# A graph attention layer: the batch loop written out, the last weight products shared 2 and 2, and the x loads moved to another queue

### What does this kernel compute?

```python
# x: (8, 2048, 256), adj: (8, 2048, 2048); Wq, Wk, Wv, Wo: (256, 256); bo: (256,)
q = split_heads(x @ Wq.T)
k = split_heads(x @ Wk.T)
v = split_heads(x @ Wv.T)
scores = einsum('bhqd,bhkd->bhqk', q, k) / sqrt(32)
scores = scores + log(adj + 1e-06)[:, None, :, :]
attn = softmax(scores, axis=-1)
out = einsum('bhqk,bhkd->bhqd', attn, v).transpose(0, 2, 1, 3).reshape(b, n, 256)
h = x + out @ Wo.T + bo
result = (h - mean(h)) / sqrt(var(h) + 1e-5)      # over the last axis
```

### What does the change do?

The batch loop of every engine becomes eight written-out batches. In the last 18 of the 128 blocks of the last batch (from block 110), VectorE multiplies tiles 2 and 3 of every block, even ones too, and GpSimd tiles 0 and 1; the semaphore counts follow from two new functions. The loads of x in the projection phase are issued by ScalarE, after its copies of the next x, and no longer by SyncE. The store of a finished chunk is issued behind the next adj piece, and the residual load moves from the end of the pass to the 7th block of the next one.

```diff
+BOTH_FROM = (NPASS - 2) * 2 * NW + 14
...
-def on_vector(i, x):
-    return i % 2 == 1 and x >= 2
+def on_vector(b, i, x):
+
+    return x >= 2 and (i % 2 == 1 or b == B - 1 and i >= BOTH_FROM)
+
+
+def vector_tiles(b, i):
+
+    both = max(0, (i + 1) // 2 - BOTH_FROM // 2) if b == B - 1 else 0
+    return NBLK * b + 2 * (i // 2) + 2 * both
+
+
+def scalar_tiles(b, i):
+    return 4 * (NBLK * b + i) - vector_tiles(b, i)
...
-        def attention_batches(engine, body):
-
-            body(0, True, False)
-            with engine.Fori(1, B - 1) as b:
-                body(b, False, False)
-            body(B - 1, False, True)
+        def attention_batches(body):
+
+            for b in range(B):
+                body(b, b == 0, b == B - 1)
...
@@ SyncE @@
-            load_x(0, 0)
-            load_x(1, 1)
...
-                if n < NCH - 2:
-                    sp.wait_ge(xb_done, n + 1)
-                    load_x(n + 2, s)
                 early_loads(n)
...
+            def load_residual(C):
+                sp.wait_ge(out_done, LEAD + 16 * C)
+                sp.dma_start(y[:, :, :].rearrange("p t d -> p (t d)"), xb_rows[bass.ds(C * P, P), :]).then_inc(xres_in, 16)
...
-                        if g == 1 and u == 15:
-                            if not (first and c == 0):
-                                store(b, c - 1)
-                            sp.wait_ge(out_done, LEAD + 16 * (NC * b + c))
-                            sp.dma_start(y[:, :, :].rearrange("p t d -> p (t d)"), xb_rows[bass.ds((NC * b + c) * P, P), :]
-                                         ).then_inc(xres_in, 16)
+                        if g == 0 and u == 6 and before:
+                            load_residual(NC * b + c - 1)
                         if step % 4 == 3:
                             piece = step // 4 + 2
                             cc, k = c + 1 + piece // (KT // 2), piece % (KT // 2)
                             if not (last and cc >= NC):
                                 sp.wait_ge(adjt_cp, (NC * b + c + 1) * KT + 2 * piece - 2)
                                 load_adj(NC * b + cc, k)
+                        if g == 1 and u == 15 and not (first and c == 0):
+                            store(b, c - 1)
...
@@ ScalarE @@
+            def load_x(n, s):
+                act.dma_start(x_in[:, s], x_rows[chunk_rows(n), :].rearrange("(t p) d -> p t d", p=P)
+                             ).then_inc(x_ready[s], 16)
...
                 if n < NCH - 1:
                     x_high(n + 1, (n + 1) % 2)
+                if n < NCH - 2:
+                    act.wait_ge(xb_done, n + 1)
+                    load_x(n + 2, s)
...
@@ GpSimd @@
-                if i % 2 == 0:
-                    pool.wait_ge(exp_b, 6 * half + 4)
+                if not on_vector(b, i, 2):
+                    pool.wait_ge(exp_b, scalar_tiles(b, i) + 4)
                     both = slot.rearrange("p (k h) q -> p k h q", k=2)
                     nc.gpsimd.tensor_tensor(both, both, adjT[:, c % 2, 2 * w:2 * w + 2, :].unsqueeze(2)
                                             .to_broadcast([P, 2, 2, QC]), ALU.mult).then_inc(mul_b, 1)
                 else:
-                    pool.wait_ge(exp_b, 6 * half + 6)
+                    pool.wait_ge(exp_b, scalar_tiles(b, i) + 2)
```

More of the change, by code:

```diff
@@ L71, in block_of @@
     return j, s, w
-def on_vector(i, x):
-    return i % 2 == 1 and x >= 2
+def on_vector(b, i, x):
[5 more added lines that the diff above has]
+    return 4 * (NBLK * b + i) - vector_tiles(b, i)
 def exp_place(i, x):
-    return 6 - x if i % 2 else x + 1
+    return 2 - x if i % 2 else x + 1
 def max_unit(j, u, last):
@@ L327, in consumed @@
                 i, x = k, item[2]
[L328 to L331, removed]
+                if on_vector(b, i, x):
+                    return mul_a, LEAD + vector_tiles(b, i) + x - 1
+                return exp_b, scalar_tiles(b, i) + exp_place(i, x)
             return y_done, LEAD + (NC * b + k) * QT + item[2] + 1
@@ L341, in _ @@
             sp.dma_start(bo_b[:, :], bo.rearrange("(a d) -> a d", a=1).to_broadcast([P, D])).then_inc(bo_ready, 16)
-            def load_x(n, s):
-                sp.dma_start(x_in[:, s], x_rows[chunk_rows(n), :].rearrange("(t p) d -> p t d", p=P)
-                             ).then_inc(x_ready[s], 16)
             def k_cols(part, b, rows, count, g):
@@ L537, in attend_batch @@
                             rden_load(b, j, 0)
-            attention_batches(sp, attend_batch)
+            attention_batches(attend_batch)
             raw_out(B - 1, NPASS - 1, 1)
@@ L542, in _ @@
             rden_load(B - 1, NPASS - 1, 1)
+            load_residual(NC * B - 1)
             store(B - 1, NC - 1)
@@ L642, in score @@
                                           qst[:, j % 2, h, :], start=True, stop=True)
-                mm.then_inc(st_a if on_vector(i, x) else st_b, 1)
+                mm.then_inc(st_a if on_vector(b, i, x) else st_b, 1)
             def ring_item(item, bank, b):
@@ L692, in attend_batch @@
                                     pe.wait_ge(mul_b, LEAD + V + 1)
-                                if x == 2 and i % 2 == 1:
-                                    pe.wait_ge(mul_a, LEAD + NBLK * b + i + 1)
+                                if x == 2 and on_vector(b, i, x):
+                                    pe.wait_ge(mul_a, LEAD + vector_tiles(b, i) + 2)
                                 h = x % 2
@@ L704, in attend_batch @@
                         ring_run(item, held, banks, b)
-            attention_batches(pe, attend_batch)
+            attention_batches(attend_batch)
         @block.scalar
@@ L712, in _ @@
                 act.sem_inc(done, LEAD)
+            def load_x(n, s):
+                act.dma_start(x_in[:, s], x_rows[chunk_rows(n), :].rearrange("(t p) d -> p t d", p=P)
+                             ).then_inc(x_ready[s], 16)
+            load_x(0, 0)
+            load_x(1, 1)
             for w in range(4):
@@ L742, in exponent @@
                 i, x = item[1], item[2]
-                half = NBLK // 2 * b + i // 2
-                if on_vector(i, x):
-                    act.wait_ge(st_a, 2 * half + x - 1)
+                if on_vector(b, i, x):
+                    act.wait_ge(st_a, vector_tiles(b, i) + x - 1)
                     nc.scalar.activation(bank, bank, ACT.Exp, scale=SCALE).then_inc(exp_a, 1)
@@ L749, in exponent @@
                         act.wait_ge(pv_done, NBLK * b + i + 1)
-                    act.wait_ge(st_b, 6 * half + exp_place(i, x))
+                    act.wait_ge(st_b, scalar_tiles(b, i) + exp_place(i, x))
                     nc.scalar.activation(pw[:, i % RB, x, :], bank, ACT.Exp, scale=SCALE).then_inc(exp_b, 1)
@@ L802, in attend_batch @@
                         normalize(b, NC - 1, t)
-            attention_batches(act, attend_batch)
+            attention_batches(attend_batch)
         @block.vector
@@ L831, in weights_a @@
                 dve.wait_ge(pv_done, NBLK * b + i + 1)
-                dve.wait_ge(exp_a, NBLK * b + i + x - 2)
+                dve.wait_ge(exp_a, vector_tiles(b, i) + x - 1)
                 nc.vector.tensor_tensor(pw[:, i % RB, x, :], bank, adjT[:, c % 2, 2 * w + 1, :], ALU.mult
@@ L924, in _ @@
             for item in prologue_ring_items():
-                if on_vector(item[1], item[2]):
+                if on_vector(0, item[1], item[2]):
                     weights_a(0, item[1], item[2], ps[:, prologue_ring()[item], :])
@@ L947, in attend_batch @@
                         turn_adj(b, *kt)
-                    a, x = (i + LB + 1, 2) if i % 2 == 0 else (i + LB, 3)
-                    if not (last and a >= NBLK):
-                        weights_a(b, a, x, ps[:, banks[("s", a, x)], :])
+                    for item in block_items(i, first, last):
+                        if item[0] == "s" and on_vector(b, item[1], item[2]):
+                            weights_a(b, item[1], item[2], ps[:, banks[item], :])
                     for item in extra:
@@ L966, in attend_batch @@
                         aggregate(b, *item[1:])
-            attention_batches(dve, attend_batch)
+            attention_batches(attend_batch)
         @block.gpsimd
@@ L1052, in attend_batch @@
                     norm_scalars(b, NC - 1)
-            attention_batches(pool, attend_batch)
+            attention_batches(attend_batch)
 _INS = ["x", "adj", "L0_gnn_Wq", "L0_gnn_Wk", "L0_gnn_Wv", "L0_gnn_Wo", "L0_gnn_bo"]
```

### Where does the old version spend its time?

The page is one execution under the profiler, slowest core; times in us unless marked ns, Lnnn a source line. Parts: engine busy times, 40 slices in busy tenths (PEclk is TensorE's granted clock), DMA queues, the critical chain, the costliest instruction groups (busy, mean ns, idle before and its releaser), DMA issues.

```text
span 4126.1 us, 95631 instructions
## 1 busy us (share of the span) xinstructions
PE 4007.0 (97%) x31504; PEld 1313.3 (32%) x31504; DVE 3629.3 (88%) x3619; ACT 2611.0 (63%) x4805; POOL 3709.7 (90%) x1259
## 2 busy tenths in 40 slices
PE   9999999999999999999999999999999999999997
PEld 5553222323332333223332333323222233322232
DVE  5678999999998999989998999989998899999992
ACT  3335666666666666666666666656666666666664
POOL 3127999999998999989998999989999999999997
PEclk9999999999999999999999999999999999999999
DMA  7996333543344333443345333543345433553320
GB/s 269 279 291 160 62 68 80 115 76 61 70 109 94 70 71 80 98 83 71 70 87 113 71 68 68 104 91 70 65 82 114 75 61 70 112 99 66 69 47 25
DMA packets 1434852, 395.48 MB, mean 96 GB/s; under 512 B 1281616, under 2 KB 1397456, under 8 KB 1434320
## 3 DMA queue, kind: packets, MB, share of 16 engines
q1 hardware_dynamic: 1434320, 388.87, 43.2%
HBM read 286.39 MB, written 84.41 MB: 90 GB/s over the span
## 4 chain that ended last, share of the span: by engine, by line
POOL 44%; PE 31%; issue 21%; SPq 1%; DMA 1%; DVE 1%; ACT 1%; POOLq 0%; ACTq 0%; DVEq 0%
POOL pw L998 25%; POOL pw L1002 16%; PE ps L696 13%; PE ps L641 7%; PE ps L595 6%; PE ps L579 4%; POOL attnT L1011 2%; POOL rstd L1031 1%; DMA adjT<-in_x 1%; PE ps L570 1%; PE ps L656 1%; SPq L386 1%; ACT pw L751 1%; DVE mpart L852 0%; SPq L354 0%
## 5 line engine op out<-in xcount | busy, mean ns | idle before, releaser
L852 DVE TENSOR_REDUCE mpart<-ps 128x4 f32<-128x2048 f32 x1024 | 2341.6, 2287 | 249.1 <-PE ps L595 222.2
L751 ACT ACTIVATE pw<-ps 128x512 f32<-128x512 f32 x3072 | 1665.6, 595 | 1239.9 <-PE ps L641 1239.8
L998 POOL TENSOR_TENSOR pw<-pw,adjT 128x2048 f32<-128x2048 f32 x512 | 2330.1, 4551 | 125.6 <-ACT pw L751 124.4
L696 PE MATMUL ps<-pw,vmain 128*33 128x512 f32 x8192 | 1946.5, 596 | 36.2 <-POOL pw L998 32.6
L1002 POOL TENSOR_TENSOR pw<-pw,adjT 128x1024 f32<-128x1024 f32 x512 | 1218.4, 2380 | 20.7 <-ACT pw L751 20.7
L641 PE MATMUL ps<-qst,kmain 98*64 98x512 f16 x8192 | 1182.2, 388 | 36.9 <-ACT pw L751 19.9
L595 PE MATMUL ps<-knat,qnat 32*128 32x512 f16 x12288 | 851.1, 379 | 2.0 <-DVE mpart L852 1.5
L833 DVE TENSOR_TENSOR pw<-ps,adjT 128x512 f32<-128x512 f32 x1024 | 681.1, 665 | 72.6 <-ACT ps L746 72.6
L696 PEld LDWEIGHTS ps<-pw,vmain 128*33 128x33 f32 x8192 | 463.4, 111 | 864.4 <-issue 664.5
L641 PEld LDWEIGHTS ps<-qst,kmain 98*64 98x64 f16 x8192 | 377.3, 109 | 992.4 <-issue 674.6
L746 ACT ACTIVATE ps<-ps 128x512 f32<-128x512 f32 x1024 | 621.0, 606 | 0.6 <-PE ps L641 0.6
(11 more groups left out here) (39 smaller groups left out, 804.8 us busy)
## 6 DMA issues: line engine op xcount, KB each, us to landing
adj_nat<-in_adj SPq DMA_DIRECT2D x2048, 64.0 KB, 2.3
qk_parts<-adjT SPq DMA_DIRECT2D x64, 512.0 KB, 4.4
qst<-qk_parts SPq DMA_DIRECT2D x192, 128.0 KB, 2.7
kmain<-qk_parts SPq DMA_DIRECT2D x192, 128.0 KB, 3.1
adjT<-in_x SPq DMA_DIRECT2D x32, 512.0 KB, 7.0
v_rows<-pw SPq DMA_DIRECT2D x32, 512.0 KB, 5.5
xb_rows<-pw SPq DMA_DIRECT2D x32, 512.0 KB, 6.2
knat<-qk_parts SPq DMA_DIRECT2D x32, 512.0 KB, 4.4
```

Source lines behind the costliest of these rows:

```text
L696: mm = nc.tensor.matmul(pvd[h * 64:h * 64 + VW, :], vmain[:, g, 2 * w + x // 2, 2 * s + h, :], pw[:, i % RB, x, :], start=(w == 0 and x < ...
L751: nc.scalar.activation(pw[:, i % RB, x, :], bank, ACT.Exp, scale=SCALE).then_inc(exp_b, 1)
L852: nc.vector.tensor_reduce(mpart[:, k % 2, :, t, kc], banks, AX_X, ALU.max).then_inc(max_red, 1)
L998: nc.gpsimd.tensor_tensor(both, both, adjT[:, c % 2, 2 * w:2 * w + 2, :].unsqueeze(2) .to_broadcast([P, 2, 2, QC]), ALU.mult).then_inc(mul ...
```

### What were the times without the change?

| | before |
|---|---|
| median of 3 runs | 4121.33 us (4119.46 to 4128.03) |
| profiled execution | 4127.91 us, span 4126.1 us |
| PE (TensorE) busy | 4007.0 us, 97% |
| POOL (GpSimd) busy | 3709.7 us, 90% |
| DVE (VectorE) busy | 3629.3 us, 88% |
| ACT (ScalarE) busy | 2611.0 us, 63% |
| chain that ended last | POOL 44%, PE 31%, issue 21% |
| DMA share, slices 2 to 4 of 40 | 9, 9, 6 tenths |

### Did it help?

New time over old: 0.9854, so faster.

| | before | changed |
|---|---|---|
| median | 4123.63 us (4 runs, 4119.46 to 4128.03) | 4063.19 us (4 runs, 4060.96 to 4066.89) |
| ratio | 1 | 0.9854, 95% interval 0.9837 to 0.9871 |
| profiled execution | 4127.91 us, span 4126.1 us | 4064.71 us, span 4062.9 us |

The kernel became 60 us faster.

A forecast was written before the change was run, and what follows sets the result against it. It took TensorE and GpSimd as both close to full in the attention phase, GpSimd alone pacing the last 18 blocks. Gains 17 + 7 + 5 + 3 = 32 us: 4121 - 32 = 4089 us, range 4068 to 4108 us.

The forecast's parts named there:

- The turns, counted as 17 us: Batch edges: TensorE stands 3.31 us at each loop turn; written out, about 6 x 3.3 = 20 us go, 17 counted.
- The sixth hole: Batch edges: six iterations have five turns and an exit, the exit priced like a turn at 3.3 us.
- ScalarE hides its waits for adj: Adj ahead of the store: ScalarE waits 36.4 us in all, most hidden by its slack; 3 us gain.
- The last 18 blocks, counted as 7 us: End of last batch: split 2 and 2, TensorE's 5.8 us replaces GpSimd's 6.80 per two blocks; up to 9, 7 counted.
- The x loads, counted as 5 us of gain: Projection phase, 130 to 230 us, DMA nearly full: another queue lets x pass ahead of adj, 5 us gain.
- The feared stop of ScalarE behind the bias sum: Before issuing x, ScalarE loses 1.3 us in each of 32 chunks, 42 us, giving about 4131 us; slower overall: chance 0.03.

### Why the prediction fell short: half of what a turn of the loop cost was missed

The main cause of the 60 us is the loop of batches that was written out: put back alone it costs 34 us, and 53 us together with SyncE's old order. The prediction had the places and the direction of the whole right, but it saw only the first of the two holes at an edge, left out the low clock behind both, and took ScalarE's wait for adj as mostly hidden.

**The turns, counted as 17 us: mis-sized.** The step was that TensorE stands for 3.3 us at a turn, times six. With the loop alone put back the changed kernel took 4097.2 us instead of 4063.2: 34 us, or 6.8 us for each of five turns. The 3.3 us were the longest of five such holes (2.0 to 3.3 us, 12.7 us together), so the first hole was even counted too high. Two costs make up the 34 us. With only TensorE, ScalarE, VectorE and GpSimd in the loop it took 16 us more: the visible hole, 1.9 to 2.5 us there, and what follows it. With only SyncE in the loop it took 18 us more: SyncE's own turn leaves 4 us without an issue (1267.27 to 1271.30 us), the 12 k loads take 8.6 to 9.6 us to issue at the five turns instead of 7.6 to 8.8, and the adj piece behind them is issued 5.2 us later than in the changed kernel (at the edge of batch 1 and 2, counted from GpSimd's scaling ahead of it), so late that ScalarE waits 25.8 us for adj over the run, against 2.2 us. That makes a second hole some 30 us behind the edge, where it doesn't look like part of the turn. In the traces the two parts come to 22 and 19 us at the five edges, against 33 us for both, so they overlap. The sixth hole, counted for the way out of the loop, doesn't exist: the ways into and out of the loop show no hole at the edge.

**ScalarE hides its waits for adj: wrong.** The step was that most of ScalarE's 36.4 us in front of adj is covered by its idle 37%, and it was counted as 3 us. ScalarE is idle in small pieces between score tiles (1239.9 us ahead of 3072 exponentials, 0.4 us each). With a single wait of 5.28 us no PSUM bank was freed, and behind it TensorE stood 3.09 us and GpSimd 3.27 us. With SyncE's old order alone put back the kernel took 4071.9 us, 9 us more than the changed one, and the order cost 19 us where the loop was there as well (4116.4 against 4097.2 us). So 10 us of the gain belong to both changes together. Each shortens the same queue of SyncE, and a longer wait costs more than in proportion: at the edge of batch 1 and 2 a wait of 2.75 us lengthened the pass behind it by 1.2 us (old order alone), and one of 5.54 us by 3.8 us (order and loop).

**The clock behind a hole: left out.** The granted clock had a mean of 0.72 and 0.62 in 4 us behind the two holes of the edge of batch 1 and 2, and 0.85 in the 4 us in which the first one ends, where it is 1.00 in the same stretches of the changed kernel. At that edge it took at most (0.15 + 0.28 + 0.38) x 4 = 3.2 us of the 10.9 us lost (63.55 + 63.20 us for the two passes around it, against 55.65 + 60.17). Over the five turns 22 us of full clock were missing before, 6.5 us with the loop alone put back, 19 us with loop and old order, none with the old order alone and none in the changed kernel. These are upper bounds, contained in the costs above and not added to them; how much of the 53 us is the clock and how much the standing itself stays open.

**The last 18 blocks, counted as 7 us: right.** The step was that TensorE, at 5.8 us or a little more for two blocks, takes over from GpSimd's 6.80 us. GpSimd scales the output once per pass, and the two distances between scalings in which these blocks lie shrank from 57.39 + 32.53 us to 53.06 + 28.93 us, 7.9 us. Spread over nine pairs that is 0.88 us each, or 5.9 us for two blocks on average. The single pairs differ: TensorE took 6.1 us in the last ones (4023.73 to 4029.79 us), and 7.1 us where the matmuls of the output projection stand between (3991.33 to 3998.43 us), which it had taken there before as well (4046.40 to 4053.50 us).

**The x loads, counted as 5 us of gain: wrong in sign, if anything.** The step was that x passes ahead of adj and saves 5 us. With the x loads back on SyncE the kernel took 4060.1 us against 4063.2, a difference that the times don't settle. The reason given for a small gain stood, that the DMA engines are full and the same bytes must move. In the full stretch there was a gain: from 130 to 230 us TensorE was idle 11.3 us before and 9.6 us in the changed kernel. But ahead of it more was lost. The first matmul starts at 9.59 us instead of 8.18, and a new wait of 3.05 us appeared at 88 us: ScalarE issued that x load 6.3 us later than SyncE did (77.66 against 71.36 us; 2.4 us of it because the kernel was already that much later), and it took 10.76 us to land. The Trainium skill (DMA: Bandwidth & Descriptors, "Issuing engines are not separate DMA queues") says that transfers issued by different engines run on the same 16 DMA engines and that only the issuing time is saved; by that rule the move gives next to nothing where those engines are full, and the runs agree. The feared stop of ScalarE behind the bias sum did come, but small: from 171 us on ScalarE issued eight of the last 15 x loads 0.03 us after the bias sum they wait for (one ended at 219.28 us, the load was issued at 219.31), having stood up to 3.4 us. The price of 42 us that was set on it didn't follow; the whole projection phase lost 4.4 us.

The account: the loop and the order together 53 us and the last blocks 8 us, 61 us, less between 0 and 5 us for x, is 56 to 61 us; 60 us were measured. With loop and old order put back the kernel stays 7 us below the kernel before (4116.4 against 4123.6 us), which leaves the last blocks and the x loads together 7 us.

### What carries over to other kernels?

A turn of a hardware loop has to be priced on every engine that makes it, the one that only issues DMAs included: look in the pass behind the edge for a wait on a load, follow it back to the queue, and ask how late that queue was when it left the edge. Add what the granted clock lacks behind each hole, and look at every turn, as the first one read need not be typical. Idle share doesn't say that an in-order engine can hide a wait; compare the longest single wait with what the buffers behind the engine hold (here three PSUM banks, and a wait of 5.28 us was too long for them). Two changes that shorten the same queue can't be priced one by one: with the queue near the point at which it is late, 10 of 53 us belonged to neither alone.

### What did the runs show of the hardware that was not expected?

- A turn of the loop left SyncE about 3 to 4 us without an issue (4.06 us with the order of the changed kernel, 3.29 us before), longer than TensorE's own hole of 1.6 to 3.3 us.
- The same 12 loads of k took 8.6 to 9.8 us to issue at the five turns where SyncE's work was in the loop, and 7.6 to 8.8 us where it was written out. The ranges overlap, and no run shows what sets the time.
- The DMA rows of the pages count 532 transfers of instructions before (275 + 257), 526 with the loop alone put back, and 380 in the changed kernel (247 + 133). That fits code that is loaded again at a turn, and it also fits the 15,000 fewer instructions; no run tells the two apart, so the cause of the standing at a turn stays open.
- A hole of TensorE of 2 to 3 us was followed by a low granted clock in some cases and not in others: before, behind the hole of 2.02 us at the edge of batch 2 and 3, the clock was 0.67 in the next full stretch of 4 us (1748 to 1752), and with only the loop put back it was 1.00 behind one of 2.28 us.
